# Loads of the small tables and of the ids split and widened, the clears of the selector buffer given to ScalarE, and the table lookup moved forward in a recommendation tower kernel

**Trace summary.** One profiled execution on the slowest core, in us unless ns is written; L12 is line 12 of the kernel. 1 busy time (PEld: TensorE's weight loads), 2 busy tenths in 40 slices (PEclk: granted clock), 3 DMA queues, 4 the chain that ended last, 5 costly groups with the idle time before them and its releaser, 6 DMA issues.

```text
span 149.1 us, 5517 instructions
## 1 busy us (share of the span) xinstructions
PE 135.1 (91%) x2404; PEld 117.3 (79%) x2404; DVE 91.7 (61%) x276; ACT 83.6 (56%) x183; POOL 85.9 (58%) x87
## 2 busy tenths in 40 slices
PE   5999799799786797999999998999999899999992
PEld 5866466367685666997989898799989799989991
DVE  2698499999999998999970953757048603000000
ACT  5716407989763429596453799045489844450031
POOL 1777777777779877877777778777774000000000
PEclk9999999999999999999999999999999999999999
DMA  4994455930111411100101411100151000040000
GB/s 152 314 268 130 118 104 101 262 85 12 18 18 24 99 22 24 13 13 13 15 15 18 103 36 24 17 17 15 17 115 24 9 7 4 4 103 12 9 4 1
DMA packets 9998, 8.81 MB, mean 59 GB/s; under 512 B 3173, under 2 KB 8661, under 8 KB 9974
## 3 DMA queue, kind: packets, MB, share of 16 engines
q1 hardware_dynamic: 6806, 5.07, 13.4%
q0 software_dynamic: 2592, 1.33, 7.4%
q10 hardware_dynamic: 576, 2.05, 3.9%
HBM read 6.67 MB, written 0.00 MB: 45 GB/s over the span
## 4 chain that ended last, share of the span: by engine, by line
PE 60%; SPq 14%; DMA 10%; ACT 10%; issue 4%; DVE 0%
PE bank L421 15%; PE bank L346 9%; PE bank L443 8%; SPq L305 8%; DMA table_sb<-in_tbl 7%; PE bank L405 7%; PE bank L371 5%; PE bank L492 4%; ACT diag L585 4%; ACT wgt L655 3%; DMA gram<-sums_raw 2%; SPq L300 2%; PE bank L469 2%; SPq L281 2%; PE bank L470 2%
## 5 line engine op out<-in xcount | busy, mean ns | idle before, releaser
L323 POOL DMA_INDIRECT emb<-in_tbl,idx x81 | 85.2, 1051 | 27.3 <-issue 24.4
L538 ACT ACTIVATE sums<-bank 128x432 f32<-128x432 f32 x32 | 17.0, 533 | 23.1 <-PE bank L421 23.1
L443 PE MATMUL bank<-sums,wgt 128*128 128x128 f32 x208 | 24.3, 277 | 1.6 <-ACT sums L538 0.8
L443 PEld LDWEIGHTS bank<-sums,wgt 128*128 128x128 f32 x208 | 23.5, 192 | 2.8 <-ACT sums L538 1.7
L585 ACT ACTIVATE diag<-emb_t 32x256 f32<-32x256 f32 (+1 forms) x48 | 24.1, 502 | 0.4
L371 PE MATMUL bank<-w_pairs,sums 128*128 128x352 f32 x52 | 18.0, 506 | 1.1 <-ACT v_or_prod L626 1.1
L626 ACT ACTIVATE v_or_prod<-bank 128x352 f32<-128x352 f32 x26 | 11.6, 465 | 12.0 <-PE bank L371 9.9
L421 PE MATMUL bank<-diag,prod 128*32 128x108 f32 x512 | 15.0, 263 | 2.4 <-issue 1.4
L748 DVE TENSOR_TENSOR v_or_prod<-v_or_prod 128x40 f32<-128x40 f32 (+18 forms) x71 | 16.8, 324 | 0.3
L371 PEld LDWEIGHTS bank<-w_pairs,sums 128*128 128x128 f32 x52 | 10.8, 211 | 7.8 <-issue 1.7
L793 DVE STREAM_TRANSPOSE emb_t<-emb 128x256 f32<-128x256 f32 (+3 forms) x24 | 8.0, 369 | 13.0 <-DMA emb<-in_tbl,idx 13.0
(11 more groups left out here) (99 smaller groups left out, 189.9 us busy)
## 6 DMA issues: line engine op xcount, KB each, us to landing
emb<-in_tbl,idx POOLq DMA_INDIRECT x81, 3.0
sums<-sums_raw SPq DMA_DIRECT2D x8, 160.0 KB
sums<-in_w_t ACTq DMA_DIRECT2D x2, 512.0 KB, 4.5
wt<-in_W_top SPq DMA_DIRECT2D x2, 512.0 KB, 8.6
ids_row<-in_ids_of SPq DMA_DIRECT2D x3, 312.5 KB
sums<-in_w_t ACTq DMA_DIRECT2D x1, 640.0 KB, 7.9
gram<-sums_raw SPq DMA_DIRECT2D x40, 8.0 KB
table_sb<-in_tbl SPq DMA_DIRECT2D x4, 156.2 KB
```

The costliest lines, as they stand in the source:

```text
L323: nc.gpsimd.indirect_dma_start(out=emb[:, q, f * K:(f + 1) * K], out_offset=None, in_=tables[ORDER[f]], in_offset=bass.IndirectOffsetOnAxi ...
L443: nc.tensor.matmul(z2_bank[:, 0:P], wgt1[:, l, :], sums1[:, l, :], start=(l == 0), stop=False)
L538: nc.scalar.activation(sums1[:, :, n * G1 * NG:(n + 1) * G1 * NG].rearrange("p l (t g) -> p l t g", g=NG), sum1_banks[n % 3][:, 0:G1 * W1] ...
```

**Timings so far.**

| what | before |
|---|---|
| median of three runs | 153.74 us (152.14 to 153.91) |
| the profiled execution, its own time | 150.92 us |
| its span | 149.1 us |
| granted TensorE clock, mean | 0.999 |
| PE busy | 135.1 us (91%), 2404 instructions |
| DVE busy | 91.7 us (61%), 276 instructions |
| ACT busy | 83.6 us (56%), 183 instructions |
| POOL busy | 85.9 us (58%), 87 instructions |
| HBM read | 6.67 MB, mean 45 GB/s |
| chain that ended last | PE 60%, SP queue 14%, DMA 10%, ACT 10%, issue 4% |

**Computes.**

```python
e = stack([tbl_f[ids[:, f]] for f in range(26)], axis=1)          # (512, 26, 32)
x1 = einsum('bik,bjk,hij->bhk', e, e, W1) + b1[None, :, None]     # W1 (128, 26, 26)
x2 = einsum('bik,bjk,hij->bhk', x1, e, W2) + b2[None, :, None]    # W2 (128, 128, 26)
z = sum(concatenate([x1, x2], axis=1), axis=-1)                   # (512, 256)
h = maximum(concatenate([z, dense_ctx], axis=1) @ W_top1 + b_top1, 0)
h = maximum(h @ W_top2 + b_top2, 0)
y = h @ W_top3                                                    # (512, 1)
```

**Modification.** A table of 125 partitions is loaded by two DMAs, of 112 and 13 partitions. The ids rows of quarters 1 to 3 are loaded to 128 partitions, not 125. The matmuls that spread the ids contract over 128 partitions, the unused ones zeroed first, instead of 9. The first load of w2 is issued on ScalarE's queue after a wait for `zero_made` and a first piece of the clearing. The clear of the second half of `diag`, a memset on VectorE, becomes two activations on ScalarE at row 6; the marks of quarter 0 come ahead of the masks on VectorE; the ones of the second half are set after the marks of quarter 1. The lookup of quarter 0 moves from row 10 to row 6, the first `lay` from row 17 to row 16, and there are eight warming matmuls where there were six.

```diff
--- before.py
+++ after.py
@@ -22,14 +22,16 @@
 SMALL = list(ROWS)
+
+PIECES = {125: ((0, 112), (112, 125)), 100: ((0, 100),)}
 NS, NSV = 5, 3
...
-WARM_LOADS, WARM_LISTS = 6, 10
+WARM_LOADS, WARM_LISTS = 8, 10
 NA = 125
-FETCH_AT, LAY_AT = 10, 17
+FETCH_AT, LAY_AT = 6, 16
 CLEAR = SQ * (F + 1) * NG // 2
@@ -112,12 +114,12 @@
         y_sb = early[0:1, :]
-        ids_small, ids_small_f = early[0:NF, 0:P].bitcast(I32), early[0:NF, P:2 * P]
+        ids_small, ids_small_f = early[0:NF, 0:P].bitcast(I32), early[:, P:2 * P]
         low_f, quot, quot_big, quot_rp = (
...
         hot_first = sb("hot_first", [NA, NALL * P])
-        ids_row = [None, *(sb(f"ids_row{q}", [NA, len(marked(q)) * P], I32) for q in range(1, NQ))]
-        hot_of_quarter = [hot_first[:], *(r[:].bitcast(F32) for r in ids_row[1:])]
+        ids_row = [None, *(sb(f"ids_row{q}", [P, len(marked(q)) * P], I32) for q in range(1, NQ))]
+        hot_of_quarter = [hot_first[:], *(r[0:NA].bitcast(F32) for r in ids_row[1:])]
         marks_sb = sb("marks_sb", [P, 2 + RP])
@@ -172,6 +174,7 @@
         small_in = sem("small_in")
+        small_cleared = sem("small_cleared")
         small_cast = sem("small_cast")
@@ -277,8 +280,9 @@
             for j, f in enumerate(SMALL):
-                n = ROWS[f] // RP
-                sp.dma_start(table_sb[0:n, j], tables[f].rearrange("(a b) k -> a (b k)", b=RP)).then_inc(tables_in, 16)
+                rows = tables[f].rearrange("(a b) k -> a (b k)", b=RP)
+                for a, b in PIECES[ROWS[f] // RP]:
+                    sp.dma_start(table_sb[a:b, j], rows[a:b]).then_inc(tables_in, 16)
             sp.wait_ge(padded, 2)
@@ -287,7 +291,7 @@
                                      bass.AP(ids_of.tensor, ids_of.offset + (SMALL[i] - OF) * B + q * P,
-                                             [[0, NA], [B, n], [1, P]])).then_inc(row_in[q], 16)
+                                             [[0, P], [B, n], [1, P]])).then_inc(row_in[q], 16)
             sp.dma_start(wt1[:], w_top1[0:2 * P].rearrange("(c p) n -> p c n", p=P)).then_inc(mlp_in, 16)
@@ -330,7 +334,7 @@
                 if q == 0:
-                    pe.wait_ge(tables_in, 16 * NALL)
+                    pe.wait_ge(tables_in, 16 * sum(len(PIECES[ROWS[f] // RP]) for f in SMALL))
                 pe.wait_ge(hot_ready, q + 1)
@@ -355,7 +359,7 @@
             for j, f in enumerate(marked(0)):
-                mm = nc.tensor.matmul(spread_ids(j), at(ident[0:NF], f - OF, (0, NA)), ids_small_f[:], start=True, stop=True)
+                mm = nc.tensor.matmul(spread_ids(j), at(ident[:], f - OF, (0, NA)), ids_small_f[:], start=True, stop=True)
             mm.then_inc(spread, 1)
@@ -588,6 +592,7 @@
                 act.wait_ge(emb_turned, 3 * q + 2)
+                act.wait_ge(ones_made, 2)
                 lay(q, 0)
@@ -599,14 +604,14 @@
+            def clear(i, o=0, n=CLEAR):
+                return nc.scalar.activation(at(diag[:], i * CLEAR + o, (1, n)), at(zero[:], 0, (0, n)), ACT.Copy)
+
             act.dma_start(w1_sb[:], w1).then_inc(w1_in, 16)
+            act.wait_ge(zero_made, 1)
+            clear(0, 0, P)
             w2_of(0)
-
-            def clear(i):
-                nc.scalar.activation(at(diag[:], i * CLEAR, (1, CLEAR)), at(zero[:], 0, (0, CLEAR)), ACT.Copy).then_inc(cleared, 1)
-
-            act.wait_ge(zero_made, 1)
-            clear(0)
+            clear(0, P, CLEAR - P).then_inc(cleared, 1)
             w2_of(1)
@@ -615,12 +620,15 @@
             w2_of(2)
-            clear(1)
+            clear(1).then_inc(cleared, 1)
             for l in range(F):
+                if l == FETCH_AT:
+                    clear(2).then_inc(cleared, 1)
+                    clear(3).then_inc(cleared, 1)
                 if l == LAY_AT:
                     act.wait_ge(emb_turned, 1)
-                    act.wait_ge(cleared, 3)
-                    act.wait_ge(ones_made, 2)
+                    act.wait_ge(cleared, 4)
+                    act.wait_ge(ones_made, 1)
                     lay(0, 0)
@@ -671,8 +679,10 @@
             nc.vector.memset(dense[:], 0.0).then_inc(padded, 1)
+            nc.vector.memset(ids_small_f[:], 0.0).then_inc(small_cleared, 1)
             dve.wait_ge(small_in, 16)
-            nc.vector.tensor_copy(ids_small_f[:], ids_small[:]).then_inc(small_cast, 1)
+            dve.wait_ge(small_cleared, 1)
+            nc.vector.tensor_copy(ids_small_f[0:NF], ids_small[:]).then_inc(small_cast, 1)
             dve.wait_ge(w1_in, 16)
@@ -715,11 +725,12 @@
                 dve.wait_ge(candidates_filled, until(1))
-                nc.vector.tensor_scalar(hot_first[:, 0:n * P], ids_row[q][:], marks_sb[0:NA, 0:1], None, ALU.is_ge).then_inc(hot_steps, 1)
+                nc.vector.tensor_scalar(hot_first[:, 0:n * P], ids_row[q][0:NA], marks_sb[0:NA, 0:1], None, ALU.is_ge).then_inc(hot_steps, 1)
                 dve.wait_ge(hot_steps, q + 2)
-                nc.vector.scalar_tensor_tensor(hot_of_quarter[q], ids_row[q][:], marks_sb[0:NA, 1:2], hot_first[:, 0:n * P], ALU.is_le,
+                nc.vector.scalar_tensor_tensor(hot_of_quarter[q], ids_row[q][0:NA], marks_sb[0:NA, 1:2], hot_first[:, 0:n * P], ALU.is_le,
                                                ALU.mult).then_inc(hot_ready, 1)
+            marks_of(0)
             for i in range(2):
@@ -876,17 +887,18 @@
-            marks_of(0)
-            nc.vector.memset(diag[:, 1], 0.0).then_inc(cleared, 1)
-            nc.vector.memset(at(prods[0], 2 * ONES, (2 * NP, SQ // 2), (1, 2)), 1.0)
-            dve.wait_ge(cleared, 3)
-            for i in range(2):
+            def ones_of(i):
+                dve.wait_ge(cleared, 2 * i + 2)
                 for g in range(NG):
...
                 last.then_inc(ones_made, 1)
+
+            nc.vector.memset(at(prods[0], 2 * ONES, (2 * NP, SQ // 2), (1, 2)), 1.0)
+            ones_of(0)
             fetch(0)
...
             marks_of(1)
+            ones_of(1)
             second_group(0)
...
             for m in range(1, M1):

```

**Effect.** The kernel now needs 1.0% more time.

| what | before | after |
|---|---|---|
| median, 20 runs each | 151.94 us (149.91 to 154.46) | 153.75 us (151.66 to 157.21) |
| ratio after to before | | 1.0102, 95% interval 1.0066 to 1.0137 |
| the profiled execution, its own time | 150.92 us | 152.53 us |
| its span | 149.1 us | 150.7 us |
| granted TensorE clock, mean | 0.999 | 0.989 |

The change makes the kernel slower by 1.0%, about 1.5 us, where 0.6% faster was forecast. The 153.74 us from which the forecast started was the median of three runs; over 20 runs the kernel before stands at 151.94 us. Ratios compare, of each kernel, the runs within 1.5% of its fastest, as some runs of either are longer; medians are of all runs.

A forecast was written before the change was run, and what follows sets the result against it. It took the first 40 us as bound by quarter 0's lookup, with GpSimd's gathers a second stream; 0.3 + 0.5, about 0.9 us with a little from less disturbed first gathers, off 153.74 gave 152.8 us, range 151.0 to 154.4.

The forecast's parts named there:

- The lookup comes forward by about 5 us: In the first 40 us: sooner tables and a lookup at row 6 bring quarter 0's lookup, starting at 17.58, about 5 us forward.
- Part is given back, net 3 us, the first list near 36: At quarter 0's lists, starting at 38.88 before: after some loss they start about 3 us earlier, near 36.
- ScalarE takes over a clear and then runs without a break: Before the first list: ScalarE's added clear and unbroken copies and selector laying give back part of the 5 us.
- The tables land sooner: At quarter 0's lookup, reached with tables in flight: sooner tables, with row 6, bring it forward by about 5 us.
- Little of the front's shift reaches the end, because the gathers are a second stream: At the last quarter: GpSimd's gathers do not wait for the front, so its 3 us gain gives the lists only 0.34 us.
- the bound of 0.34 us: At the last quarter: most its lists can gain from an earlier front, start at 119.13 less selector laid at 118.79.
- The gathers start 0.5 us sooner: At GpSimd's first gathers: they may start some 0.5 us sooner, as ids no longer share queues with w2's first load.
- The way to the slower side, gathers lengthened by 3 us: In the gather stream: wider-spread tables and earlier VectorE work lengthen it by 3 us, giving 156.8 us; slower by over 2%: 0.05.

**Why the prediction was wrong.**

The main cause of the measured 1.0% is the place of the lookup: at row 6 TensorE reaches it 4.23 us before the tables have landed. With the lookup back at row 10 and everything else of the change kept, the first list starts at 36.43 us instead of 39.86 and the ratio to the kernel before is 0.9934 (0.9867 to 1.0002) instead of 1.0102 (1.0066 to 1.0137). The row numbers alone, put into the kernel before, cost 2.3% (0.5 to 4.2%).

- **The lookup comes forward by about 5 us.** Mis-sized: it came forward by 3.09 us (14.49 against 17.58). It waits for the tables, not for the row, and splitting the 125-partition loads brings these forward by only so much. With the tables in one piece again it started at 18.29 us.
- **Part is given back, net 3 us, the first list near 36.** This is the step that failed: it came at 39.86, 0.98 us later than before. Two terms were left out. TensorE takes its work in order, so moving the lookup from row 10 to row 6 puts four rows of 0.593 us, 2.37 us, behind the wait instead of into it. And the 4.23 us of standing still dropped the granted clock to 0.5, the 1.2 GHz level, so that the lookup took 6.27 us instead of 4.58. With 3.09 us gained, 2.37 and 1.69 lost the sum is +0.97 us. Each term was seen by itself: 15 extra matmuls in the gap gave 4.58 us and a first list at 38.86; the lookup at row 10 took both terms away, first list at 36.43 (39.86 - 2.37 - 1.69 is 35.80, and the tables landed 0.63 us later in that execution). The loss of clock behind the wait agrees with the Trainium skill, "TensorE: Matmul & The Clock Gate", section "Why this matters for your kernels", by which gaps between bursts of matmuls in mid-kernel halve the clock; here the granted clock reads 0.50 between 16 and 18 us, right behind the gap.
- **ScalarE takes over a clear and then runs without a break.** True, but not what gives anything back: in the changed kernel the two clears of row 6 run from 10.65 to 13.81 us, ahead of the 7.57 us in which ScalarE waits for the next row, and with the lookup at row 10 they end at 17.56 us, ahead of the next copy at 20.34.
- **The tables land sooner.** Right. They landed at 14.49 us with pieces of 112 and 13 partitions and at 18.29 us in one piece. The Trainium skill, "DMA: Bandwidth & Descriptors", section "Why a DMA increments its semaphore by 16 and not by 1", says that such a load is split over as many DMA engines, up to 16, as divide its slowest dimension: by that rule, as an estimate, 16 for 112 and 5 for 125. The 3.80 us agree with it; no row here counts the engines of one load.
- **Little of the front's shift reaches the end, because the gathers are a second stream.** As far as the runs show, right for a front that comes earlier: 2.45 us earlier at the first list gave 0.66% (about 1.0 us, with an interval that just reaches no gain at all), and 1.9% once five gathers were left out as well, where that cut alone gives the kernel before 0.5%. It says nothing of a front that comes later. That passes on about in full: 0.98 us at the first list became 1.0% (1.5 us), 4.01 us (row numbers alone) became 2.3% (3.5 us), 4.80 us (tables in one piece) became 3.5% (5.4 us). The way is the chain of lists and small transfers: in the profiled execution of each of these kernels the last quarter's lists wait for `gram`, and start 2.02, 3.16 and 5.02 us later than before. The forecast used the bound of 0.34 us on one side only and gave no thought to the first list coming later.
- **The gathers start 0.5 us sooner.** Mis-sized: the first started at 4.25 against 4.34 us. The last was issued 0.94 us earlier, by shorter gathers on the way, but its data were waited for until 116.06 against 115.40 us, and the last quarter's lists waited for the small transfers in any case.
- **The way to the slower side, gathers lengthened by 3 us.** Not what happened in the changed kernel, whose last gather is issued 0.94 us earlier than before. With the lookup at row 10 it did happen in the profiled execution, of 155.97 us: three gathers beside VectorE's sums over the V matrix (the copied-out results of the 26 rows) took 4.12, 2.65 and 3.01 us, and the last one was issued 3.85 us later than before.

Half a microsecond of the 1.5 us stays unassigned. The quarter between 71.52 and 98.78 us took 27.26 us against 26.03, with one of the small transfers on SyncE's queue at 1.31 us instead of 0.59; that is one execution, and it was not tried. Nor is the changed kernel's second loss of clock explained: the five of its executions with a mean granted clock of 0.989, the profiled one among them, took 151.66 to 152.53 us, and the fifteen with 0.967 to 0.978 took 152.61 to 157.21.

**What to carry to other kernels.**

An operation that waits for a load belongs, in an in-order queue, behind all the work that needs no load: count what stands ahead of the wait and what is left behind it, and compare the end of the first with the landing of the data before the operation is moved forward. A wait on TensorE can cost more than its length: here waits of 2.48 to 7.92 us ahead of the lookup each cost another 1.69 or 1.70 us in it, and waits of up to 1.49 us cost nothing more, so price both. Where two streams meet at the end, a front that comes earlier is worth at most the slack to the second stream, while one that comes later was charged about in full here.

**What was not expected of the hardware.**

- The granted clock of the profile reads 1.00 for the first 6 us in every kept trace, yet the eight spreading matmuls, 16 records, of the same code took 3.77 us in one execution of the kernel before and 2.01 us in one of the kernel before with five later gathers left out. How soon TensorE reaches its rate differs by execution, and what it gains there turns into a longer wait for the tables (1.08 against 3.07 us) and then into a lookup of 6.27 us instead of 4.58. The first of the two shows its pace: copies of the rows' results 1.17 us apart at first, then 0.71, where a row later costs 0.593.

```profile
9.93 0.46 ACT L626 ACTIVATE v_or_prod<-bank 128x352 f32<-128x352 f32 x1 [2.46 <-PE bank L371]
11.10 0.46 ACT L626 ACTIVATE v_or_prod<-bank 128x352 f32<-128x352 f32 x1 [0.71 <-PE bank L371]
12.27 0.46 ACT L626 ACTIVATE v_or_prod<-bank 128x352 f32<-128x352 f32 x1 [0.71 <-PE bank L371]
12.98 1.06 ACT L626 ACTIVATE v_or_prod<-bank 128x352 f32<-128x352 f32 x2 [0.24 <-PE bank L371]
```

- The lower clock level does not need a long gap just ahead of it. In the kernel before with five gathers left out the granted clock fell to 0.50 between 8 and 10 us, where TensorE had stood still for no more than 0.15 us at a time since 1.52 us.

```profile
8.00:10.00 2.00, 2.00 (x5) 1.19 (x4) 1.90 (x6) 0.93 (x2) 1.49 (x2) 0.50 1.07 307
```

- Gathers on GpSimd, 0.95 us as a rule, took up to 2.67 us before, 2.23 us after, and 4.12 us with the lookup at row 10, the longest each time within the stretch in which VectorE adds the columns of the V matrix. The Trainium skill, "GPSIMD Engine Reference", section "Key points", says that GpSimd shares its SBUF interfaces with VectorE and contends with instructions that have two SBUF inputs, which those adds have; the place of the long gathers agrees. But the products of 29.58 to 32.36 us in the kernel before have two SBUF inputs as well and left the gathers at 0.94 to 1.03 us, and no run here took the adds away.
